# The last gated units of a gated cross-attention layer: transposed into two score banks, behind the eight high-part down products of tile 14

## The chip, the cores and the metric

One core of a Trainium2 chip runs the whole kernel. The metric is device time in microseconds (us): the median of three runs of the kernel before is 264.77 us (264.73 to 264.82).

## The reference, cut to what matters

A layer of a Flamingo-like model works on 2048 rows `x` of 256 numbers, with 1601 context rows. First comes a gated cross attention, then a gated mixture of eight low-rank experts, of which each row uses the best two:

```
x = x + tanh(g_xattn) * xattn(layernorm(x), ctx)
z = layernorm(x)
logits = z @ Wg.T + bg                      # 8 experts
gates, idx = top_k(logits, 2); gates = softmax(gates)
h = gelu(einsum('nd,erd->enr', z, W1))      # 8 x 64 hidden units
out = sum over the two: gates * 2 * einsum('enr,edr->ned', h, W2)[idx]
x = x + tanh(g_ffn) * out
```

The change lies in the last step of the expert part alone.

## The kernel before, in words

The rows are split into 16 tiles of 128 (`TILES`, so `last` is 15). The attention takes the first 200 us or so and is untouched. Then every tile passes through the same steps of the expert part, all written out by hand, with each engine's own program order and semaphores between the engines:

- `up(t)`: TensorE multiplies the normalized tile with the expert weights into two score banks: `S[0]` and `S[1]` for even tiles, `S[2]` and `S[3]` for odd ones.
- `gelu(t)` (ScalarE) writes the 512 hidden units into `hid`; `route` and `spread_gates` (VectorE) find each expert's gate.
- Gating: for most tiles `gate_hidden` (GpSimd) multiplies all units by their gates. For tiles 14 and 15 the two halves are split: the first by GpSimd (L463, semaphore `s_gated`), the second by VectorE (`gate_half`, L1459, semaphore `s_gated2`).
- `transpose_hidden(t)` (TensorE): four 128x128 transposes of the gated units into one bank: `A[1]` for odd tiles, `B` for even ones.
- `hT_high(t)` (ScalarE, L1087) copies that bank, rounded, to `hT_hi`; `hT_low(t)` (VectorE, L1409) subtracts the copy from the bank and gives `hT_lo`, the rest that rounding left.
- `down(t)` (TensorE): 12 products into `A[0]` or, for tiles 13 and 15, into `T`. For each of four groups of units three are made by `three` (L470 to L472): high by high, high by the weights' low part, low by high.
- `finish(t)` (VectorE, L1413) scales the result and adds it to `X`; SyncE stores it, two tiles at a time (L375), the last two tiles one by one (L378).

Storage is reused, so the trace shows other names: `ctx_nat` is `hid`, and `ctxT_hi` and `ctxT_lo` are `hT_hi` and `hT_lo`. On TensorE each product is a weight load (PEld) and a matmul (PE).

At the end TensorE's program reads: `down(13)`; wait for both gated halves of tile 15 and for `hT_lo` of tile 14; four transposes of tile 15's units (L861), two into `A[1]` and two into `B`; `down(14)`; the products of tile 15. Bank `B` is the one that `hT_low(14)` reads, and so the wait for it stands ahead of these transposes. ScalarE and VectorE take the last tile in two halves, each from its own bank: `hT_high_half` (L1093) and the loop at L1475. Tile 15's eight products with high units (L870, L871) wait half by half for L1093, its four with low units (L875) for L1475, and all of them for `finish(13)`, which empties `T`.

Of the kernel before, what the change touches and what calls it, by code (L numbers as in the profile page):

```python
# [24 lines left out]
ALU = mybir.AluOpType  # L25
# [6 lines left out]
P = 128  # L32
# [4 lines left out]
def flamingo_layer(nc, x, ctx_1024, g_xattn, g_ffn, Wq, bq, Wk, bk, Wv, bv, Wo, bo, Wg, bg, W1, W2, out):  # L37
# [21 lines left out]
    ET = ER // P  # L59
# [6 lines left out]
    with ExitStack() as ctx:  # L66
        def sb(name, shape, dt=F32):
            return ctx.enter_context(nc.sbuf_tensor(name, shape, dt))

        def bank(name):  # L70
            return ctx.enter_context(nc.psum_tensor(name, [P, 512], F32))

        def sem(name):
            return ctx.enter_context(nc.semaphore(name))
# [3 lines left out]
        ident = sb("ident", [P, P])  # L78
# [63 lines left out]
        w2T_hi = sb("w2T_hi", [P, ET, D], F32R)  # L142
        w2T_lo = sb("w2T_lo", [P, ET, D], F32R)
# [5 lines left out]
        def reuse(w):  # L149

            flat, b = w[:].rearrange("p a k -> p (a k)"), 2 * ER
            return (flat[:, 0:b].rearrange("p (b a n) -> p b a n", b=2, a=ET),
                    flat[:, b:b + 2 * D].rearrange("p (b a n) -> p b a n", b=2, a=DC))

        hT_hi, zT_hi = reuse(ctxT_hi)
        hT_lo, zT_lo = reuse(ctxT_lo)
# [14 lines left out]
        S = [bank(f"S{c}") for c in range(4)]  # L171
        A = [bank(f"A{c}") for c in range(2)]
        T = bank("T")
        B = bank("B")
# [48 lines left out]
        s_gelu = sem("gelu_ready"); s_gated = sem("hidden_gated"); s_gated2 = sem("second_half_gated")  # L223
        s_hT = sem("hidden_transposed"); s_hT_hi = sem("hT_hi_ready"); s_hT_lo = sem("hT_lo_ready")
        s_down = sem("down_product"); s_final = sem("final_ready"); s_out = sem("out_stored")

        def f32(ap):

            return ap.bitcast(F32)
# [5 lines left out]
        def VO_bank(n):  # L235

            return (*A, S[3], S[0])[n % 4][:, 0:D]
# [16 lines left out]
        def down_bank(t):  # L254

            return (T if t in (TILES - 3, TILES - 1) else A[0])[:, 0:D]
# [210 lines left out]
        def _(pe):  # L467
            def three(dst, lhs_hi, lhs_lo, rhs_hi, rhs_lo, first, last):

                pe.matmul(dst, lhs_hi, rhs_hi, start=first, stop=False)  # L470
                pe.matmul(dst, lhs_hi, rhs_lo, start=False, stop=False)  # L471
                return pe.matmul(dst, lhs_lo, rhs_hi, start=False, stop=last)  # L472
# [32 lines left out]
            for jc in range(DC):  # L505
                for cc in range(DC):
                    mm = pe.matmul((T, A[1])[jc][:, 0:D], wk[:, cc, jc * P:(jc + 1) * P], wq_c[:, cc, :],
                                   start=(cc == 0), stop=(cc == DC - 1))
# [5 lines left out]
            for i in range(DC):  # L514
                for cc in range(DC):
                    mm = pe.matmul(A[0][:, i:i + 1], wq_c[:, cc, i * P:(i + 1) * P], bk_col[:, cc:cc + 1],
                                   start=(cc == 0), stop=(cc == DC - 1))
# [23 lines left out]
            for u in range(DC * 4):  # L541
# [10 lines left out]
                for jc in range(DC):  # L552
                    mm = three(S[u % 4][:, 0:kn], wkq_hi[:, jc, fc * P:(fc + 1) * P],
                               wkq_lo[:, jc, fc * P:(fc + 1) * P], ctxT_hi[:, jc, k0:k0 + kn],
                               ctxT_lo[:, jc, k0:k0 + kn], jc == 0, jc == DC - 1)
# [24 lines left out]
            for jc in range(DC):  # L580
                for cc in range(DC):
                    mm = pe.matmul(A[1][:, jc * D:(jc + 1) * D], wv[:, cc, jc * P:(jc + 1) * P], woT[:, cc, :],
                                   start=(cc == 0), stop=(cc == DC - 1))
# [110 lines left out]
            for n in range(KT):  # L694
# [5 lines left out]
                for jc in range(DC):  # L700
                    mm = three(VO_bank(n)[0:k, :], ctxT_hi[:, jc, n * P:n * P + k],
                               ctxT_lo[:, jc, n * P:n * P + k], wvo_hi[:, jc, :], wvo_lo[:, jc, :],
                               jc == 0, jc == DC - 1)
# [19 lines left out]
            last = TILES - 1  # L723
# [30 lines left out]
            def down(t):  # L754

                par = t % 2
                pe.wait_ge(s_hT_hi, t + 1)
                pe.wait_ge(s_hT_lo, t + 1)
                if t == 0:
                    pe.wait_ge(s_x1, TILES)  # L760
                elif t == last - 2:
                    pe.wait_ge(s_zT_lo, TILES)
                elif t == last - 1:
                    pe.wait_ge(s_final, last - 2)
                else:
                    pe.wait_ge(s_final, t)
                for et in range(ET):
                    mm = three(down_bank(t), hT_hi[:, par, et, :], hT_lo[:, par, et, :],
                               w2T_hi[:, et, :], w2T_lo[:, et, :], et == 0, et == ET - 1)
                mm.then_inc(s_down, 1)  # L770
# [82 lines left out]
            transpose_hidden(last - 1)  # L853
            down(last - 2)

            pe.wait_ge(s_gated, TILES)
            pe.wait_ge(s_gated2, 2)
            pe.wait_ge(s_hT_lo, last)
            flat = hid[:, 1].rearrange("p e r -> p (e r)")
            for et in range(ET):  # L860
                mm = pe.transpose((A[1], B)[et // 2][:, (et % 2) * P:(et % 2 + 1) * P], flat[:, et * P:(et + 1) * P],  # L861
                                  ident[:])
                if et % 2 == 1:
                    mm.then_inc(s_hT, 1)
            down(last - 1)
            pe.wait_ge(s_final, last - 1)
            for h in range(2):
                pe.wait_ge(s_hT_hi, TILES + h)
                for et in range(2 * h, 2 * h + 2):
                    pe.matmul(down_bank(last), hT_hi[:, 1, et, :], w2T_hi[:, et, :], start=(et == 0), stop=False)  # L870
                    pe.matmul(down_bank(last), hT_hi[:, 1, et, :], w2T_lo[:, et, :], start=False, stop=False)  # L871
            for h in range(2):
                pe.wait_ge(s_hT_lo, TILES + h)
                for et in range(2 * h, 2 * h + 2):
                    mm = pe.matmul(down_bank(last), hT_lo[:, 1, et, :], w2T_hi[:, et, :], start=False,  # L875
                                   stop=(et == ET - 1))
            mm.then_inc(s_down, 1)


# [1 line left out]
        def _(act):  # L881
# [16 lines left out]
            flat = lambda w: w.rearrange("p a d -> p (a d)")  # L898
# [191 lines left out]
            def hT_high_half(h):  # L1090

                act.wait_ge(s_hT, TILES + h)
                act.activation(hT_hi[:, 1, 2 * h:2 * h + 2, :].rearrange("p a d -> p (a d)"), (A[1], B)[h][:, 0:2 * P],  # L1093
                               ACT.Copy).then_inc(s_hT_hi, 1)

            gelu(0)
# [35 lines left out]
            for h in range(2):  # L1132
                hT_high_half(h)
# [3 lines left out]
        def _(dve):  # L1137
# [40 lines left out]
            flat = lambda w: w.rearrange("p a d -> p (a d)")  # L1178
# [232 lines left out]
            def finish(t):  # L1411
                dve.wait_ge(s_down, t + 1)
                dve.scalar_tensor_tensor(out=tile_of(t), in0=down_bank(t), scalar=ffn_scale[:], in1=tile_of(t),  # L1413
                                         op0=ALU.mult, op1=ALU.add).then_inc(s_final, 1)
# [5 lines left out]
            last = TILES - 1  # L1420
# [51 lines left out]
            for h in range(2):  # L1472
                dve.wait_ge(s_hT_hi, TILES + h)
                dst, hi = (w[:, 1, 2 * h:2 * h + 2, :].rearrange("p a d -> p (a d)") for w in (hT_lo, hT_hi))
                dve.tensor_tensor(dst, (A[1], B)[h][:, 0:2 * P], f32(hi), ALU.subtract).then_inc(s_hT_lo, 1)  # L1475
            finish(last - 1)
            finish(last)

# [24 lines left out]
```

## Time and profile before

| what | us |
|---|---|
| median of three runs | 264.77 |
| profiled execution, its own time | 264.53 |
| span of the profile (first to last instruction) | 262.7 |
| TensorE matmuls busy, of the span | 256.1 |
| granted TensorE clock, share of full speed | 1.00 |

TensorE is busy in 97% of the span and its granted clock is at full speed throughout. 264.53 less 262.7 leaves 1.8 us outside the span. A busy TensorE is not one at its peak, since matmuls overlap one another: a product that takes 0.28 us is followed by the next after about 0.12 us.

### The profile page before, as it was taken

The numbers are of one execution on the slowest core, as the hardware profiler recorded it, in microseconds if no ns is written. First come the engines' busy times: TensorE is split into PE (matmuls) and PEld (weight loads), VectorE is DVE, ScalarE is ACT, GpSimd is POOL, SyncE is SP. The second block draws the span as 40 slices with busy tenths as digits, with TensorE's granted clock in tenths as the row PEclk, the third lists the DMA queues.
The fourth block names the chain that finished last, engine by engine and source line by source line (L and its number), as shares of the span: only waits on it lengthen the run. The fifth ranks groups of instructions, "written<-read, shape, count | busy, mean of one in ns | idle before, by whom it ended". The sixth has DMA issues, their size and how long they took to land.

```text
span 262.7 us, 5658 instructions
## 1 busy us (share of the span) xinstructions
PE 256.1 (97%) x2092; PEld 252.4 (96%) x2092; DVE 194.4 (74%) x472; ACT 152.0 (58%) x330; POOL 101.9 (39%) x138
## 2 busy tenths in 40 slices
PE   7899999999999999999999999999999999999995
PEld 6899999999999999999999999999998999999984
DVE  0886697897977985977788578668584596778783
ACT  3464635897566665574764664555694364555631
POOL 1021010473471373365176136238569052333220
PEclk9999999999999999999999999999999999999999
DMA  6770500100000000000000000000000011011112
GB/s 186 259 309 24 138 1 0 34 0 2 10 4 0 10 2 0 13 1 4 10 2 0 13 0 0 3 9 2 11 3 1 0 39 38 12 36 42 41 40 84
DMA packets 8131, 9.11 MB, mean 35 GB/s; under 512 B 3797, under 2 KB 6440, under 8 KB 7848
## 3 DMA queue, kind: packets, MB, share of 16 engines
q1 hardware_dynamic: 7560, 8.75, 10.1%
q8 instruction: 17, 0.28, 0.4%
q10 hardware_dynamic: 544, 0.00, 0.1%
q14 instruction: 10, 0.08, 0.1%
HBM read 5.98 MB, written 2.10 MB: 31 GB/s over the span
## 4 chain that ended last, share of the span: by engine, by line
PE 87%; DVE 3%; DMA 2%; ACT 2%; POOL 2%; issue 1%; SPq 1%; DVEq 0%; ACTq 0%; POOLq 0%
PE S L470 14%; PE S L472 13%; PE S L471 13%; PE A L470 11%; PE A L472 11%; PE A L471 10%; DMA ctx_nat<-in_ctx 2%; PE B L751 1%; PE T L720 1%; PE T L471 1%; PE T L470 1%; PE T L472 1%; PE T L572 1%; PE A L751 1%; POOL pT_lo L416 1%
## 5 line engine op out<-in xcount | busy, mean ns | idle before, releaser
L470 PE MATMUL S<-xnT_hi,KQ_hi 128*128 128x256 f32 (+1 forms) x208 | 59.0, 284 | 0.0
L472 PE MATMUL S<-xnT_hi,KQ_lo 128*128 128x256 f32 (+1 forms) x208 | 58.3, 280 | 0.0
L471 PE MATMUL S<-xnT_lo,KQ_hi 128*128 128x256 f32 (+1 forms) x208 | 58.2, 280 | 0.0
L470 PE MATMUL A<-VO_hi,pT_hi 128*128 128x258 f32 x192 | 55.4, 288 | 0.0
L472 PE MATMUL A<-VO_hi,pT_lo 128*128 128x258 f32 x192 | 54.5, 284 | 0.0
L471 PE MATMUL A<-VO_lo,pT_hi 128*128 128x258 f32 x192 | 54.3, 283 | 0.0
L416 POOL TENSOR_TENSOR pT_lo<-ctx_nat,pT_hi 128x512 fp32r<-128x512 f32 (+1 forms) x28 | 33.8, 1213 | 48.2 <-ACT pT_hi L957 48.1
L416 POOL TENSOR_TENSOR pT_lo<-sT_odd,pT_hi 128x512 fp32r<-128x512 f32 (+1 forms) x28 | 33.9, 1214 | 37.3 <-ACT pT_hi L957 37.2
L470 PEld LDWEIGHTS S<-xnT_hi,KQ_hi 128*128 128x128 f32 (+1 forms) x208 | 38.3, 184 | 0.5 <-issue 0.5
L471 PEld LDWEIGHTS S<-xnT_lo,KQ_hi 128*128 128x128 f32 (+1 forms) x208 | 38.3, 184 | 0.0
L472 PEld LDWEIGHTS S<-xnT_hi,KQ_lo 128*128 128x128 f32 (+1 forms) x208 | 38.3, 184 | 0.0
L471 PEld LDWEIGHTS A<-VO_lo,pT_hi 128*128 128x128 f32 x192 | 36.4, 190 | 0.0
L470 PEld LDWEIGHTS A<-VO_hi,pT_hi 128*128 128x128 f32 x192 | 36.4, 189 | 0.0
L472 PEld LDWEIGHTS A<-VO_hi,pT_lo 128*128 128x128 f32 x192 | 36.2, 188 | 0.0
L1218 DVE TENSOR_REDUCE max_parts<-sT_odd 128x256 f32<-128x1024 f32 (+1 forms) x12 | 26.3, 2200 | 11.3 <-ACT sT_odd L943 11.3
L1218 DVE TENSOR_REDUCE max_parts<-ctx_nat 128x256 f32<-128x1024 f32 (+1 forms) x12 | 26.2, 2190 | 7.8 <-ACT ctx_nat L943 7.8
L449 POOL TENSOR_TENSOR ctx_nat<-ctx_nat,expert_gate 128x512 f32<-128x512 f32 x14 | 14.6, 1043 | 32.1 <-DVE expert_gate L1402 32.1
L943 ACT ACTIVATE ctx_nat<-S 128x512 f32<-128x512 f32 (+1 forms) x28 | 15.5, 564 | 19.7 <-PE S L472 19.6
L943 ACT ACTIVATE sT_odd<-S 128x512 f32<-128x512 f32 (+1 forms) x28 | 15.9, 567 | 18.5 <-PE S L472 18.3
L957 ACT ACTIVATE pT_hi<-sT_odd 128x512 fp32r<-128x512 f32 (+1 forms) x28 | 16.5, 591 | 6.7 <-PE A L472 6.7
L957 ACT ACTIVATE pT_hi<-ctx_nat 128x512 fp32r<-128x512 f32 (+1 forms) x28 | 16.6, 596 | 5.3 <-PE A L472 5.2
L470 PE MATMUL S<-w1T_hi,ctxT_hi 128*128 128x260 f32 x64 | 18.5, 289 | 0.0
(198 smaller groups left out, 644.5 us busy)
## 6 DMA issues: line engine op xcount, KB each, us to landing
X<-in_x SPq DMA_DIRECT2D x2, 1024.0 KB, 10.6
out<-X SPq DMA_DIRECT2D x7, 256.0 KB, 2.0
ctx_nat<-in_ctx SPq DMA_DIRECT2D x2, 512.0 KB, 5.5
ctx_nat<-in_ctx SPq DMA_DIRECT2D x2, 256.0 KB, 3.6
w_kv<-in_L_ffn_W SPq DMA_DIRECT2D x1, 512.0 KB, 3.9
w_out<-in_L_ffn_W SPq DMA_DIRECT2D x2, 256.0 KB, 4.9
pT_lo<-pT_hi SPq DMA_DIRECT2D x8, 63.0 KB
wq<-in_L_xattn_Wq SPq DMA_DIRECT2D x1, 256.0 KB, 4.5
```

The source lines that it names most:

```text
L416: pool.tensor_tensor(piece_part(pT_lo, i), piece_part(sT[g % 2], i), f32(piece_part(pT_hi, i)), ALU.subtract).then_inc(s_pT_lo, 1)
L449: pool.tensor_tensor(hid[:, par], hid[:, par], expert_gate[:, par, :].unsqueeze(2).to_broadcast([P, E, R]), ALU.mult).then_inc(s_gated, 1)
L470: pe.matmul(dst, lhs_hi, rhs_hi, start=first, stop=False)
L471: pe.matmul(dst, lhs_hi, rhs_lo, start=False, stop=False)
L472: return pe.matmul(dst, lhs_lo, rhs_hi, start=False, stop=last)
L572: mm = pe.transpose(xn_bank(g)[:, at:at + P], xn[:, h, dc * P:(dc + 1) * P], ident[:])
L720: mm = pe.transpose(z_bank(t)[:, dc * P:(dc + 1) * P], zb[:, par, dc * P:(dc + 1) * P], ident[:])
L751: mm = pe.transpose(hidden_bank(t)[:, et * P:(et + 1) * P], flat[:, et * P:(et + 1) * P], ident[:])
L943: act.activation(piece_part(sT[g % 2], i), S[slot(g, i) % 4][0:k, 0:len(PIECES[i]) * Q], ACT.Copy).then_inc(s_copy, 1)
L957: act.activation(piece_part(pT_hi, i), piece_part(sT[g % 2], i), ACT.Copy).then_inc(s_pT_hi, 1)
L1218: dve.reduce_max(max_parts[:, s, :], sT[g % 2][:, n0:n1, :].rearrange("p n q -> p q n"), AX_X).then_inc(s_set, 1)
```

## The change

Tile 14's twelve down products are taken apart: its eight products with high units (`down_high`) are put ahead of the transposes of tile 15's units, its four with low units (`down_low`) behind them. The transposes write `S[0]` and `S[1]` in place of `A[1]` and `B`, so that they no longer wait for `hT_low(14)`; they wait for `gelu(14)` instead, the last reader of these two banks. The same products are added up in the same bank, in another order. ScalarE and VectorE read the halves from the new banks; nothing else of theirs changes.

```diff
+            pe.wait_ge(s_hT_hi, last)
+            pe.wait_ge(s_final, last - 2)
+            down_high(last - 1, range(ET))
+
+            pe.wait_ge(s_gelu, last)
+            pe.wait_ge(s_gated2, 2)
             pe.wait_ge(s_gated, TILES)
-            pe.wait_ge(s_gated2, 2)
-            pe.wait_ge(s_hT_lo, last)
             flat = hid[:, 1].rearrange("p e r -> p (e r)")
             for et in range(ET):
-                mm = pe.transpose((A[1], B)[et // 2][:, (et % 2) * P:(et % 2 + 1) * P], flat[:, et * P:(et + 1) * P],
-                                  ident[:])
+                mm = pe.transpose(S[et // 2][:, (et % 2) * P:(et % 2 + 1) * P], flat[:, et * P:(et + 1) * P], ident[:])
                 if et % 2 == 1:
                     mm.then_inc(s_hT, 1)
-            down(last - 1)
+            pe.wait_ge(s_hT_lo, last)
+            down_low(last - 1, range(ET)).then_inc(s_down, 1)
             pe.wait_ge(s_final, last - 1)
```

`down_high(t, tiles)` issues for each group of units the product with `w2T_hi` and the one with `w2T_lo`; `down_low` the one of `hT_lo` with `w2T_hi`. Tile 15's products now come from the same two functions, in their old order.

TensorE's program at the first place, before: the end of `down(13)` (into `T`), the four transposes (L861), the first products of `down(14)` (into `A0`).

```order
L472 MATMUL T<-w2T_hi,ctxT_lo 128x256
L861 MATMUL A1<-ident,ctx_nat 128x128 [waits hT_lo_ready,second_half_gated,hidden_gated]
L861 MATMUL A1<-ident,ctx_nat 128x128
L861 MATMUL B<-ident,ctx_nat 128x128 x2
L470 MATMUL A0<-w2T_hi,ctxT_hi 128x256 [waits final_ready,hT_lo_ready,hT_hi_ready]
L471 MATMUL A0<-w2T_lo,ctxT_hi 128x256
L472 MATMUL A0<-w2T_hi,ctxT_lo 128x256
```

The same place of TensorE now: behind the end of `down(13)` stand the eight high products of tile 14 (L859 and L860 by turns, of which the first two are shown).

```order
L470 MATMUL T<-w2T_hi,ctxT_hi 128x256
L471 MATMUL T<-w2T_lo,ctxT_hi 128x256
L472 MATMUL T<-w2T_hi,ctxT_lo 128x256
L859 MATMUL A0<-w2T_hi,ctxT_hi 128x256 [waits final_ready,hT_hi_ready]
L860 MATMUL A0<-w2T_lo,ctxT_hi 128x256
```

What moved there: the transposes with their three waits have gone behind the eight products, and the first of these waits for `finish(12)` and `hT_high(14)` alone. The second place, TensorE before: the end of `down(14)` and the first products of tile 15, into `T`.

```order
L470 MATMUL A0<-w2T_hi,ctxT_hi 128x256
L471 MATMUL A0<-w2T_lo,ctxT_hi 128x256
L472 MATMUL A0<-w2T_hi,ctxT_lo 128x256
L870 MATMUL T<-w2T_hi,ctxT_hi 128x256 [waits hT_hi_ready,final_ready]
L871 MATMUL T<-w2T_lo,ctxT_hi 128x256
```

And now: the last two high products of tile 14, the transposes (L878), the four low products of tile 14 (L865) and the first of tile 15.

```order
L859 MATMUL A0<-w2T_hi,ctxT_hi 128x256
L860 MATMUL A0<-w2T_lo,ctxT_hi 128x256
L878 MATMUL S0<-ident,ctx_nat 128x128 [waits hidden_gated,second_half_gated,gelu_ready]
L878 MATMUL S0<-ident,ctx_nat 128x128
L878 MATMUL S1<-ident,ctx_nat 128x128 x2
L865 MATMUL A0<-w2T_hi,ctxT_lo 128x256 [waits hT_lo_ready]
L865 MATMUL A0<-w2T_hi,ctxT_lo 128x256 x3
L859 MATMUL T<-w2T_hi,ctxT_hi 128x256 [waits hT_hi_ready,final_ready]
L860 MATMUL T<-w2T_lo,ctxT_hi 128x256
```

Between the transposes and tile 15's first high product there are now four products, where there were twelve.

## Rows read from the trace of the kernel before

**Rows 1.** The page's first line.
```profile
span 262.7 us, 5658 instructions
```

**Rows 2.** Chain that ended last, 250 to 264 us: start us, us, what.
```profile
255.87 0.61 DVE ctxT_lo L1409
256.48 0.14 issue
```

**Rows 3.** TensorE's waits from 225 us on: us in total, times, longest.
```profile
PE A L861 <- DVE ctxT_lo L1409: 1.0, 1, 1.0
```

**Rows 4.** Timeline of TensorE, 255 to 264 us: start, us, line [idle <-releaser].
```profile
255.31 0.28 PE L472 MATMUL T<-w2T_hi,ctxT_lo 128*128 128x256 f32 x1
...
256.58 0.20 PEld L861 LDWEIGHTS A<-ident,ctx_nat 128*128 128x128 f32 x2 [1.21 <-POOL ctx_nat L463]
...
257.00 0.36 PE L470 MATMUL A<-w2T_hi,ctxT_hi 128*128 128x256 f32 x1
...
257.20 0.27 PE L471 MATMUL A<-w2T_lo,ctxT_hi 128*128 128x256 f32 x1
...
258.38 0.19 PEld L870 LDWEIGHTS T<-w2T_hi,ctxT_hi 128*128 128x128 f32 x1
258.49 0.28 PE L870 MATMUL T<-w2T_hi,ctxT_hi 128*128 128x256 f32 x1
...
259.42 0.64 PE L875 MATMUL T<-w2T_hi,ctxT_lo 128*128 128x256 f32 x4
```

**Rows 5.** Timeline of ScalarE, VectorE and GpSimd, 250 to 264 us.
```profile
250.74 0.66 ACT L1074 ACTIVATE ctx_nat<-S 128x256 f32<-128x256 f32 x2 [1.32 <-DVE logits L1373]
...
254.16 0.48 DVE L1413 SCALAR_TENSOR_TENSOR X<-A,ffn_scale,X 128x256 f32<-128x256 f32 x1
...
254.39 0.58 ACT L1087 ACTIVATE ctxT_hi<-B 128x512 fp32r<-128x512 f32 x1
...
255.48 0.86 POOL L463 TENSOR_TENSOR ctx_nat<-ctx_nat,expert_gate 128x256 f32<-128x256 f32 x1 [2.11 <-DVE expert_gate L1402]
...
256.38 0.48 DVE L1413 SCALAR_TENSOR_TENSOR X<-T,ffn_scale,X 128x256 f32<-128x256 f32 x1
...
257.06 0.38 ACT L1093 ACTIVATE ctxT_hi<-A 128x256 fp32r<-128x256 f32 x1 [2.09 <-PE A L861]
257.34 0.38 ACT L1093 ACTIVATE ctxT_hi<-B 128x256 fp32r<-128x256 f32 x1
...
257.48 0.42 DVE L1475 TENSOR_TENSOR ctxT_lo<-A,ctxT_hi 128x256 fp32r<-128x256 f32 x1 [0.62 <-ACT ctxT_hi L1093]
257.82 0.41 DVE L1475 TENSOR_TENSOR ctxT_lo<-B,ctxT_hi 128x256 fp32r<-128x256 f32 x1
258.69 0.48 DVE L1413 SCALAR_TENSOR_TENSOR X<-A,ffn_scale,X 128x256 f32<-128x256 f32 x1 [0.46 <-PE A L472]
260.10 0.48 DVE L1413 SCALAR_TENSOR_TENSOR X<-T,ffn_scale,X 128x256 f32<-128x256 f32 x1 [0.93 <-PE T L875]
```

**Rows 6.** Timeline about the first tile's transposes, 201 to 203 us.
```profile
201.60 1.04 POOL L449 TENSOR_TENSOR ctx_nat<-ctx_nat,expert_gate 128x512 f32<-128x512 f32 x1
202.69 0.14 PEld L751 LDWEIGHTS B<-ident,ctx_nat 128*128 128x128 f32 x1 [0.67 <-POOL ctx_nat L449]
```

**Rows 7.** Stores on SyncE's queue in the timeline, 255 to 264 us; L378's landing times.
```profile
256.89 0.33 SPq L375 DMA_DIRECT2D out<-X  x1
259.20 1.74 SPq L378 DMA_DIRECT2D out<-X  x2
DMA to landing us min/median/max: 1.7/1.7/1.7
```

**Rows 8.** DMA in 229 to 234 us: queues; the store, KB, us to landing.
```profile
q8 instruction: 1, 0.02, 1.2%
...
out<-X SPq DMA_DIRECT2D x1, 256.0 KB, 4.2
```

**Rows 9.** DMA in 236 to 240 us: the next store.
```profile
out<-X SPq DMA_DIRECT2D x1, 256.0 KB, 2.0
```

More of the change, by code:

```diff
@@ L854, in _, with down_high, down_low @@
             down(last - 2)
+            def down_high(t, tiles):
+                for et in tiles:
+                    pe.matmul(down_bank(t), hT_hi[:, t % 2, et, :], w2T_hi[:, et, :], start=(et == 0), stop=False)
+                    pe.matmul(down_bank(t), hT_hi[:, t % 2, et, :], w2T_lo[:, et, :], start=False, stop=False)
+            def down_low(t, tiles):
+                for et in tiles:
+                    mm = pe.matmul(down_bank(t), hT_lo[:, t % 2, et, :], w2T_hi[:, et, :], start=False,
+                                   stop=(et == ET - 1))
+                return mm
+            pe.wait_ge(s_hT_hi, last)
[3 more added lines that the diff above has]
+            pe.wait_ge(s_gated2, 2)
             pe.wait_ge(s_gated, TILES)
-            pe.wait_ge(s_gated2, 2)
-            pe.wait_ge(s_hT_lo, last)
             flat = hid[:, 1].rearrange("p e r -> p (e r)")
             for et in range(ET):
-                mm = pe.transpose((A[1], B)[et // 2][:, (et % 2) * P:(et % 2 + 1) * P], flat[:, et * P:(et + 1) * P],
-                                  ident[:])
+                mm = pe.transpose(S[et // 2][:, (et % 2) * P:(et % 2 + 1) * P], flat[:, et * P:(et + 1) * P], ident[:])
                 if et % 2 == 1:
                     mm.then_inc(s_hT, 1)
-            down(last - 1)
+            pe.wait_ge(s_hT_lo, last)
+            down_low(last - 1, range(ET)).then_inc(s_down, 1)
             pe.wait_ge(s_final, last - 1)
@@ L868, in _ @@
                 pe.wait_ge(s_hT_hi, TILES + h)
-                for et in range(2 * h, 2 * h + 2):
-                    pe.matmul(down_bank(last), hT_hi[:, 1, et, :], w2T_hi[:, et, :], start=(et == 0), stop=False)
-                    pe.matmul(down_bank(last), hT_hi[:, 1, et, :], w2T_lo[:, et, :], start=False, stop=False)
+                down_high(last, range(2 * h, 2 * h + 2))
             for h in range(2):
                 pe.wait_ge(s_hT_lo, TILES + h)
-                for et in range(2 * h, 2 * h + 2):
-                    mm = pe.matmul(down_bank(last), hT_lo[:, 1, et, :], w2T_hi[:, et, :], start=False,
-                                   stop=(et == ET - 1))
+                mm = down_low(last, range(2 * h, 2 * h + 2))
             mm.then_inc(s_down, 1)
@@ L1092, in hT_high_half @@
                 act.wait_ge(s_hT, TILES + h)
-                act.activation(hT_hi[:, 1, 2 * h:2 * h + 2, :].rearrange("p a d -> p (a d)"), (A[1], B)[h][:, 0:2 * P],
+                act.activation(hT_hi[:, 1, 2 * h:2 * h + 2, :].rearrange("p a d -> p (a d)"), S[h][:, 0:2 * P],
                                ACT.Copy).then_inc(s_hT_hi, 1)
@@ L1474, in _ @@
                 dst, hi = (w[:, 1, 2 * h:2 * h + 2, :].rearrange("p a d -> p (a d)") for w in (hT_lo, hT_hi))
-                dve.tensor_tensor(dst, (A[1], B)[h][:, 0:2 * P], f32(hi), ALU.subtract).then_inc(s_hT_lo, 1)
+                dve.tensor_tensor(dst, S[h][:, 0:2 * P], f32(hi), ALU.subtract).then_inc(s_hT_lo, 1)
             finish(last - 1)
```

## Prediction

> **What bounds the kernel now.** I first read the page's head for the span, 262.7 us [rows 1]; the profiled execution's own time is 264.53 us, so 1.83 us lie outside the span, and the median of 264.77 us is 0.24 us above that execution. I make the sum inside the span and carry the difference over to the median. Next I read the chain of waits at the end of the program, since the change touches only the last 8 us. There the chain runs on VectorE through `hT_low(14)` until 256.48 us, spends 0.14 us on the hand-over [rows 2], and goes on with the four transposes of tile 15 on TensorE. From there TensorE's products follow one another up to the last `finish`. The list of TensorE's waits says the same: from 225 us on there is one alone, 1.0 us ahead of line 861 [rows 3]. So two things decide the end: when the transposes may begin, and how many products stand between them and the last one.
>
> The timeline of TensorE gives the pace [rows 4]. The last product of `down(13)` starts at 255.31. The first weight load of the transposes starts at 256.58 and the first product after them at 257.00, 0.42 us later. The second product after the transposes comes 0.20 us after the first; from then on there is one each 0.117 us (the eight from 258.49 to 259.42 take 0.93 us). A weight load starts 0.11 us ahead of its matmul (258.38 and 258.49).
>
> **The change part by part.**
>
> *The eight high products of tile 14 go ahead of the transposes.* They need `hT_high(14)`, which ends at 254.39 + 0.58 = 254.97, and `A0` emptied by `finish(12)`, which ends at 254.64 [rows 5]. Both are over when `down(13)` has issued its last product, so the eight start at 255.31 + 0.12 = 255.43, the last of them at 255.43 + 7 x 0.117 = 256.25, and the slot behind them is at 256.36. They cost nothing on the path, since TensorE stands still there until 256.58. If that cover were gone, they would cost what they cost today, 8 x 0.117 = 0.94 us. Behind the transposes they save that 0.94 us.
>
> *The transposes lose the wait for `hT_low(14)`.* What remains is GpSimd's half of the gating, which ends at 255.48 + 0.86 = 256.34 [rows 5]; VectorE's half is over by 255.87, where the chain passes to the next instruction [rows 2]. The added wait for `gelu(14)` is long met, at 250.74 + 0.66 = 251.40 [rows 5], and so banks `S0` and `S1` are free. The profile is at odds with itself on what TensorE waited for: the matmul's list names VectorE [rows 3], the weight load's row GpSimd [rows 4]. An earlier wait that only GpSimd ended shows its price: the product of 201.60 + 1.04 = 202.64 released a weight load at 202.69, 0.05 us later [rows 6]. Here the load comes 0.24 us after GpSimd's end and 0.10 us after VectorE's, so I take VectorE as the releaser. The load then starts at 256.34 + 0.05 = 256.39 in place of 256.58: 0.19 us earlier. The bounds: nothing, if GpSimd was the releaser after all and its signal needs 0.24 us here; and 0.24 us, if the load starts with GpSimd's end itself (the slot behind the eight, 256.36, forbids no more than that). I take 0.19, the row that shows the very hand-over.
>
> *The walk behind the transposes.* First low product of tile 14 at 256.39 + 0.42 = 256.81, then 257.01, 257.13, 257.24; `hT_low(14)` has ended at 256.48, so its wait costs nothing. The next slot is 257.36, for tile 15's first high product. It waits for ScalarE's copy of the first half. That copy ended at 257.06 + 0.38 = 257.44 with the transposes at their old time [rows 5], so now at 257.25, and the next engine started 0.04 us behind it (257.48): 257.29 for the weight load, whose free time is 257.36 - 0.11 = 257.25. This adds 0.04 us: the copy, until now hidden behind twelve products, is now covered by four and becomes late by this little. Its bounds are nothing, and 0.15 us if the load cannot start ahead and the full 0.11 us is paid behind it. I take 0.04: the first high product at 257.40. `finish(13)`, which empties `T`, ends at 256.86 [rows 5], earlier. Eight products follow: the low ones start at 257.40 + 8 x 0.117 = 258.34. The second half's copy (257.72 - 0.19 = 257.53) is needed at 257.87, and VectorE's halves (257.90 and 258.23 less 0.19: 257.71 and 258.04) are needed at 258.34 and 258.57. So nothing else waits. The four low products start at 258.34, against 259.42 today: 1.08 us earlier.
>
> *What the ends look like.* `finish(15)` moves with them, from 260.10 to 259.02. VectorE must have done `finish(14)` first: its bank is complete at about 257.24 + 0.30 = 257.54, VectorE is busy with the halves until 258.04, and then it takes 0.48 us [rows 5], to 258.52. Half a microsecond is left. The two last stores were issued at 259.20 and 260.61 (a group of 1.74 us whose second takes 0.33) and each landed after 1.7 us [rows 7]; now they are issued at about 258.54 and 259.53, still 1.0 us apart. The last landing and the end of the span move by the same 1.08 us.
>
> The sum: -0.94 (eight products hidden) - 0.19 (earlier transposes) + 0.04 (the copy) = -1.09; the walk, in rounded steps, gives -1.08 us, which I keep. Span 262.7 - 1.08 = 261.6, the profiled execution about 263.45, and the median 264.77 - 1.08 = **263.7 us**. With the bounds of the unknown terms this case reaches from -0.94 - 0.24 = -1.18 (263.6) to -0.94 + 0.15 = -0.79 (264.0).
>
> **The rivals.** A measurement of this kernel tells a difference from no change at about 0.2%, 0.53 us: faster means under 264.24, slower over 265.30.
>
> *GpSimd was the releaser.* The weight load's row says so [rows 4]. Then the transposes stay at 256.58, the eight products are hidden all the same, and the copy is late by the same 0.04: -0.90, 263.9 us. Against it speak the 0.05 us of rows 6. Chance 0.12.
>
> *An instruction load meets a store.* One store needed 4.2 us to land where one packet of 0.02 MB of the instruction queue ran in its time [rows 8]; the next store, with none, needed 2.0 us [rows 9]. TensorE's program is read in such blocks, and its end now runs about a microsecond earlier, so the load that today meets nothing may meet the store issued at 256.89 [rows 7]. That store would land at 261.1 in place of 258.9, harmless by itself; but the packets of one DMA engine would be about 2.2 us late, and those of the last two stores queue behind them. From 260.6 (the landing at 261.1 less about 0.5) the last two need about 0.4 each, so the last lands near 261.8 in place of 261.2: the gain shrinks by about 0.55, to 264.2 us, at the edge of what can be told. Chance 0.08, half of it within 0.2%. The Trainium skill, "Runtime: NRT & Kernel Launch", section "Instruction fetch mechanics", has the sequencer fetch 16 KiB blocks of 256 instructions by a DMA queue of its own while it runs the block before, the cost "mostly hidden". By that rule this rival costs nothing and the time is 263.7; the store of 4.2 us shows that what is hidden from TensorE need not be hidden from a store.
>
> *The hand-over moves to VectorE, and the time does not change.* If `finish(14)` or the halves came later than I walk them by more than the 0.50 us left before `finish(15)`, VectorE would set the end. To eat the gain down to under 0.53 us they would have to be 1.05 us late; their durations are rows of today and their order is unchanged, which speaks against it. About 264.4 us, chance 0.05.
>
> *Slower: the last store is the one that an instruction load meets.* One place, the store issued at 259.53; price 4.2 - 2.0 = 2.2 us [rows 8, 9]; 263.7 + 2.2 = 265.9 us. It decides from the point where the hold-up exceeds 1.08 us. Against it: the last two stores both landed after 1.7 us [rows 7], so no load holds them up today, and an earlier program end moves the loads further ahead. Chance 0.03.
>
> **How the numbers follow.** The forecast has 0.72, from 263.6 to 264.0. Faster by over 0.2%: 0.72 + 0.12 + 0.04 = 0.88; within: 0.04 + 0.05 = 0.09; slower: 0.03. The range of 8 in 10 goes from 263.5, 0.1 us below the best case for what the walk rounds, to 264.2, where the instruction load still ends.
>
> **What would show it.** In the changed profile TensorE should have eight products from 255.43 on, a gap of about 0.1 us at 256.4 ahead of the transposes with GpSimd as releaser, four products of tile 14, hardly a gap before tile 15's first, and the last `finish` at about 259.0. If the transposes still begin at 256.58, the second term is wrong; if a gap of over 0.1 us stands at 257.3, the copy is dearer than taken; if all that is as walked and the span is not 1.08 us shorter, the stores took it. I would be wrong in sign only through the stores.

## The result, and the profile after

The changed kernel takes 263.79 us (median of seven runs, 263.63 to 264.21) against 264.73 us (264.53 to 265.18) for the kernel before in the same set. The ratio is 0.9966, with a 95% interval of 0.9954 to 0.9977: 0.90 us less, between 0.61 and 1.22. The forecast was 263.7 us, and 1.08 us less.

The page's first line, and TensorE's timeline over the end (start, us, line); these rows answer to [rows 1] and [rows 4].

```profile
span 262.0 us, 5658 instructions
```

```profile
255.37 0.28 PE L472 MATMUL T<-w2T_hi,ctxT_lo 128*128 128x256 f32 x1
...
255.49 0.28 PE L859 MATMUL A<-w2T_hi,ctxT_hi 128*128 128x256 f32 x1
...
256.31 0.28 PE L860 MATMUL A<-w2T_lo,ctxT_hi 128*128 128x256 f32 x1
...
256.52 0.42 PEld L878 LDWEIGHTS S<-ident,ctx_nat 128*128 128x128 f32 x4
...
256.93 0.72 PE L865 MATMUL A<-w2T_hi,ctxT_lo 128*128 128x256 f32 x4
...
257.49 0.19 PEld L859 LDWEIGHTS T<-w2T_hi,ctxT_hi 128*128 128x128 f32 x1
257.52 0.36 PE L859 MATMUL T<-w2T_hi,ctxT_hi 128*128 128x256 f32 x1
...
257.72 0.28 PE L860 MATMUL T<-w2T_lo,ctxT_hi 128*128 128x256 f32 x1
...
258.53 0.63 PE L865 MATMUL T<-w2T_hi,ctxT_lo 128*128 128x256 f32 x4
```

The eight high products of tile 14 start between 255.49 and 256.31, in the old gap. The transposes' load follows at 256.52, the four low products at 256.93, and tile 15's first product at 257.52. This execution reached `down(13)`'s last product 0.06 us later than the one of before (255.37 against 255.31), although nothing ahead of it was changed. From here on I therefore measure from the start of that product; the **tail** is the time from there to the start of the last `finish`.

The other engines at the same place (compare [rows 5]), and SyncE's last stores with their landing times (compare [rows 7]).

```profile
255.54 0.86 POOL L463 TENSOR_TENSOR ctx_nat<-ctx_nat,expert_gate 128x256 f32<-128x256 f32 x1 [2.10 <-DVE expert_gate L1415]
...
256.99 0.66 ACT L1106 ACTIVATE ctxT_hi<-S 128x256 fp32r<-128x256 f32 x2 [1.96 <-PE S L878]
257.41 0.76 DVE L1488 TENSOR_TENSOR ctxT_lo<-S,ctxT_hi 128x256 fp32r<-128x256 f32 x2 [0.49 <-ACT ctxT_hi L1106]
...
258.08 0.48 DVE L1426 SCALAR_TENSOR_TENSOR X<-A,ffn_scale,X 128x256 f32<-128x256 f32 x1
...
259.21 0.48 DVE L1426 SCALAR_TENSOR_TENSOR X<-T,ffn_scale,X 128x256 f32<-128x256 f32 x1 [0.65 <-PE T L865]
```

```profile
258.59 1.59 SPq L378 DMA_DIRECT2D out<-X  x2
```

```profile
DMA to landing us min/median/max: 1.9/2.1/2.4
```

The tail is 259.21 - 255.37 = 3.84 us, where it was 260.10 - 255.31 = 4.79: 0.95 us shorter, and 1.08 were forecast. The stores take back some more: they landed 1.7 us after their issue before, now 2.4 us (tile 14) and 1.9 us (tile 15), and the issue of the last one took 0.46 us in place of 0.33. By the trace's packets a 16 KB instruction load that began at 258.65 and took 1.16 us kept tile 14's last packet until 260.44, where most of that store was through by 259.9. In the kernel before, this load ran from 258.49 to 259.75, in the pause between the packets of two stores (until 258.55, and from 260.03 on). So the load has hardly moved; tile 14's packets, which now begin at 259.42, have come into its time. From the start of `down(13)`'s last product to the last landing it is 6.20 us in place of 7.03: of the tail's 0.95 us, 0.83 arrive. The span is only 0.7 us shorter, as this execution began the tail 0.06 us later too.

### The profile page after: what moved, and what is told of

It reads as the page before. It is cut to its first block, busy times and chain, and to the rows that moved or that the text cites. A ratio compares the mean times of both kernels' runs of the same rounds, so it can differ in the third digit from the quotient of the medians.

```text
span 262.0 us, 5658 instructions
## 1 busy us (share of the span) xinstructions
PE 256.3 (98%) x2092; PEld 252.5 (96%) x2092; DVE 194.3 (74%) x472; ACT 152.0 (58%) x330; POOL 101.9 (39%) x138
## 4 chain that ended last, share of the span: by engine, by line
PE 89%; DMA 2%; POOL 2%; ACT 2%; DVE 2%; SPq 1%; issue 1%; ACTq 0%; POOLq 0%
PE S L470 14%; PE S L471 14%; PE S L472 14%; PE A L470 11%; PE A L472 11%; PE A L471 11%; DMA ctx_nat<-in_ctx 2%; PE B L751 1%; PE T L472 1%; PE T L470 1%; PE T L471 1%; PE T L720 1%; PE A L751 1%; PE T L572 1%; POOL pT_lo L416 1%; DVE max_parts L1231 1%
```

## The experiments

All kernels were timed in five rounds against the kernel before, which had a median of 264.60 to 264.62 us in the three sets of runs. Each text on record speaks of the profile of one execution and of the time; the tails below are from the profiles.

### The waits in another order (e1_waits_swapped)

Ahead of the transposes and ahead of tile 15's first product TensorE has more waits than its weight load carries. In the traces the load carries, at both places, the wait that stands first in the program; the rest go into a semaphore instruction of 0.05 us ahead of it.

```diff
+            pe.wait_ge(s_gated, TILES)
             pe.wait_ge(s_gelu, last)
             pe.wait_ge(s_gated2, 2)
-            pe.wait_ge(s_gated, TILES)
...
-            pe.wait_ge(s_final, last - 1)
             for h in range(2):
                 pe.wait_ge(s_hT_hi, TILES + h)
+                if h == 0:
+                    pe.wait_ge(s_final, last - 1)
```

> In the changed kernel the wait that comes last stands, at two places, in a separate instruction ahead of the weight load, while the load itself carries a wait that was met long before: GpSimd's half of the gating ahead of the transposes (load 0.105 us after the signal) and ScalarE's first copy ahead of tile 15's first product (also 0.105 us). Here the order of the waits is swapped, so that the load carries the late one. Theory (the separate instruction costs the path about 0.07 us at each place): both loads come about 0.03 to 0.04 us after their signals, and from the start of down(13)'s last product to the start of the last finish it takes 3.69 us in place of 3.84. Rival (the delay is that of the signal itself, wherever the wait stands): both loads still 0.1 us behind, 3.84 us. In the time the difference is 0.15 us at most, near what five rounds tell.

Timeline of this kernel: the last product of `down(13)`, GpSimd's half, the two loads in question, the last `finish`.

```profile
255.32 0.28 PE L472 MATMUL T<-w2T_hi,ctxT_lo 128*128 128x256 f32 x1
...
255.49 0.86 POOL L463 TENSOR_TENSOR ctx_nat<-ctx_nat,expert_gate 128x256 f32<-128x256 f32 x1 [2.10 <-DVE expert_gate L1416]
...
256.40 0.42 PEld L878 LDWEIGHTS S<-ident,ctx_nat 128*128 128x128 f32 x4
...
257.31 0.19 PEld L859 LDWEIGHTS T<-w2T_hi,ctxT_hi 128*128 128x128 f32 x1
...
259.03 0.48 DVE L1427 SCALAR_TENSOR_TENSOR X<-T,ffn_scale,X 128x256 f32<-128x256 f32 x1 [0.59 <-PE T L865]
```

GpSimd ends at 256.35 and the load comes 0.05 us later; in the changed kernel it was 256.40 and 256.52, 0.12 later. The tail is 259.03 - 255.32 = 3.71 us, as the theory says, 0.13 shorter than in the changed kernel. But the time is the same: 263.8 us (ratio 0.9968, 0.9957 to 0.9979). The DMA view of the stretch from 257 to 261.5 us, with the landing times of the last two stores behind it, says where the 0.13 went.

```profile
q8 instruction: 1, 0.02, 2.2%
...
out<-X SPq DMA_DIRECT2D x1, 256.0 KB, 3.1
out<-X SPq DMA_DIRECT2D x2, 128.0 KB, 2.4
```

```profile
DMA to landing us min/median/max: 2.1/2.4/2.6
```

By these views the store of tiles 12 and 13 needed 3.1 us, where it needed 2.0 in the changed kernel, and the two last ones 2.6 and 2.1. The trace's packets show it in detail. The load of 16 KB on the instruction queue ran from 257.95 to 259.51. Eight of the 128 packets of the store of tiles 12 and 13, a sixteenth, started from 259.50 to 260.41, the others by 258.5. Tile 15's packets began at 260.38, 0.84 us after the issue as in an undisturbed store, but went on to 261.14, where they would have ended by 260.85. Each store raises its semaphore by 16 signals as it lands: fifteen of the store of tiles 12 and 13 were there at 258.90, its last one only at 261.00, 4.1 us after the issue. The 3.1 us of the view is too low: all stores count on one semaphore, and tile 14's first signal, at 260.02, was counted as the sixteenth. From `down(13)`'s last product to the last landing it is 6.29 us, 0.09 more than in the changed kernel in spite of the shorter tail. This is the second rival of the prediction, on the store that it named and with the landing that it gave (261.1); the last landing came 2.06 us after its issue in place of 1.73, so 0.33 us late, where the rival had 0.55.

### One part alone: the banks (e2_banks_only)

```diff
+            pe.wait_ge(s_gated, TILES)
+            pe.wait_ge(s_gelu, last)
             pe.wait_ge(s_gated2, 2)
-            pe.wait_ge(s_hT_lo, last)
...
-                mm = pe.transpose((A[1], B)[et // 2][:, (et % 2) * P:(et % 2 + 1) * P], flat[:, et * P:(et + 1) * P],
-                                  ident[:])
+                mm = pe.transpose(S[et // 2][:, (et % 2) * P:(et % 2 + 1) * P], flat[:, et * P:(et + 1) * P], ident[:])
...
```

> One part alone: the transposes write S0 and S1 and no longer wait for hT_low(14), but all twelve products of tile 14 stay behind them. Theory (TensorE waited for VectorE's hT_low; without it for GpSimd): the transposes' first load comes 0.13 to 0.2 us earlier than in the kernel before, and from down(13)'s last product to the last finish it takes 4.6 to 4.66 us against 4.79: a gain of 0.15 us, not to be told from no change in the time. Rival (GpSimd was the releaser already): no earlier load, 4.79 us.

```profile
255.81 0.28 PE L472 MATMUL T<-w2T_hi,ctxT_lo 128*128 128x256 f32 x1
...
255.98 0.86 POOL L463 TENSOR_TENSOR ctx_nat<-ctx_nat,expert_gate 128x256 f32<-128x256 f32 x1 [2.10 <-DVE expert_gate L1401]
...
256.89 0.42 PEld L861 LDWEIGHTS S<-ident,ctx_nat 128*128 128x128 f32 x4 [1.01 <-POOL ctx_nat L463]
...
260.40 0.48 DVE L1412 SCALAR_TENSOR_TENSOR X<-T,ffn_scale,X 128x256 f32<-128x256 f32 x1 [0.93 <-PE T L874]
```

The load comes 1.08 us after `down(13)`'s last product began, against 1.27 before: 0.19 us earlier and 0.05 us behind GpSimd's end. The tail is 4.59 us, 0.20 shorter. So VectorE was the releaser before, and the rival that named GpSimd falls. The time, 264.55 us (0.9999, 0.9990 to 1.0008), does not show it. In this execution the whole tail stands 0.5 us later than in the one of before; 0.33 us of this shift is there at 9 us and 0.42 to 0.49 from 41 us on, so most of it comes from the first microseconds.

### The other part alone: the products (e3_products_only)

```diff
-            pe.wait_ge(s_gelu, last)
-            pe.wait_ge(s_gated2, 2)
             pe.wait_ge(s_gated, TILES)
+            pe.wait_ge(s_gated2, 2)
+            pe.wait_ge(s_hT_lo, last)
...
-                mm = pe.transpose(S[et // 2][:, (et % 2) * P:(et % 2 + 1) * P], flat[:, et * P:(et + 1) * P], ident[:])
+                mm = pe.transpose((A[1], B)[et // 2][:, (et % 2) * P:(et % 2 + 1) * P], flat[:, et * P:(et + 1) * P],
+                                  ident[:])
...
```

> The other part alone: the eight high products ahead of the transposes, which write A1 and B as before and wait for hT_low(14). Theory (the eight are hidden in the old gap, the banks bring only 0.13 us): 4.79 - 0.94 + 0.12 (the copy is late for tile 15's first product, as in the changed kernel) = 3.97 us from down(13)'s last product to the last finish; time 0.8 us under the kernel before, 0.1 above the changed one. Rival (without the new banks the transposes are held up further, the two parts need each other): the load of the transposes more than 0.1 us later than in the kernel before.

```profile
255.28 0.28 PE L472 MATMUL T<-w2T_hi,ctxT_lo 128*128 128x256 f32 x1
...
256.55 0.20 PEld L878 LDWEIGHTS A<-ident,ctx_nat 128*128 128x128 f32 x2 [0.26 <-POOL ctx_nat L463]
...
257.53 0.19 PEld L859 LDWEIGHTS T<-w2T_hi,ctxT_hi 128*128 128x128 f32 x1
...
259.24 0.48 DVE L1426 SCALAR_TENSOR_TENSOR X<-T,ffn_scale,X 128x256 f32<-128x256 f32 x1 [0.65 <-PE T L865]
```

The transposes' load stands where it stood before (1.27 us), and the tail is 3.96 us: the products alone bring 0.83 of the changed kernel's 0.95 us. The time is 263.86 us (0.9970, 0.9957 to 0.9982). The wait of 0.26 us that is left names GpSimd, although the load comes 0.24 us behind GpSimd's end. The row names the wait that the load itself carries, which is GpSimd's here as in [rows 4]; the wait for VectorE stands in the semaphore instruction ahead of it, at 256.48 here and at 256.51 in the kernel before. That is why the profile seemed at odds with itself.

### Six products ahead in place of eight (e5_six_ahead)

```diff
-            down_high(last - 1, range(ET))
+            down_high(last - 1, range(3))
...
+            down_high(last - 1, range(3, ET))
             pe.wait_ge(s_hT_lo, last)
             down_low(last - 1, range(ET)).then_inc(s_down, 1)
```

> Six of tile 14's eight high products ahead of the transposes, two behind them with the four low ones. Theory (behind the transposes TensorE has too little work to cover ScalarE's copy, by 0.12 us): the two extra products fill that gap first, so that the gap ahead of tile 15's first product is gone and the way from down(13)'s last product to the last finish is 3.96 us, 0.12 longer than in the changed kernel. Rival (no such gap, every product behind the transposes costs its 0.117 us): 4.07 us. The transposes begin when GpSimd is done in either case.

```profile
256.41 0.42 PEld L878 LDWEIGHTS S<-ident,ctx_nat 128*128 128x128 f32 x4 [0.33 <-issue]
...
257.50 0.19 PEld L859 LDWEIGHTS T<-w2T_hi,ctxT_hi 128*128 128x128 f32 x1
```

The tail is 259.22 - 255.30 = 3.92 us, 0.08 longer than in the changed kernel. The transposes' load comes 0.04 us earlier than there, 1.11 us after `down(13)`'s last product; from that load to the last `finish` it is 0.12 us longer, as the theory says. Two products behind the transposes, 0.23 us of work, cost half of that, since they first fill the gap ahead of tile 15's first product. Time 263.81 us (0.9970, 0.9958 to 0.9982).

### The instruction load moved away from the stores (e6_more_waits, e7_before_more_waits, e10_change_more_waits, e13_few_waits)

One wait that was met at the start of the program is added to the score products of the attention; the trace counts 52 more semaphore instructions on TensorE, and seven in the kernel with few.

```diff
                 bank = bank_of_slot(slot(g, i))
+                pe.wait_ge(s_ident, 1)
                 for j, n in enumerate(PIECES[i]):
```

In the kernel with swapped waits:

> The kernel with swapped waits, and in every score product of the attention one more wait of TensorE on a semaphore that was met at the start. These some 50 extra instructions cost TensorE nothing that shows, but shift the place of its program at which the last 16 KB instruction load comes, by about 3 us forward, to about 255 us, where no store moves. Theory (in the kernel with swapped waits that load, from 257.95 on, held up one DMA engine's share of the store of tiles 12 and 13 to 260.4, and behind it those of the last two stores, so that the last landed 2.06 us after its issue): now the last store lands 1.73 us after its issue, the way to the last finish stays 3.71 us, and the time is 0.3 us under the 263.8 of the kernel with swapped waits. Rival (the stores hold one another up since they stand closer, 1.07 us apart): still 2.0 us or more, 263.8.

```profile
255.33 0.28 PE L472 MATMUL T<-w2T_hi,ctxT_lo 128*128 128x256 f32 x1
...
259.04 0.48 DVE L1428 SCALAR_TENSOR_TENSOR X<-T,ffn_scale,X 128x256 f32<-128x256 f32 x1 [0.59 <-PE T L866]
```

The landing times of its last two stores, and the DMA view of 257 to 261.5 us, in which no packet of an instruction queue is left:

```profile
DMA to landing us min/median/max: 1.7/1.7/1.7
```

```profile
out<-X SPq DMA_DIRECT2D x1, 256.0 KB, 2.0
out<-X SPq DMA_DIRECT2D x2, 128.0 KB, 1.7
```

The tail is 3.71 us as in the kernel with swapped waits, all three stores land in their old times, and the time is 263.51 us (263.46 to 263.58; ratio 0.9955, 0.9941 to 0.9968). This is 0.3 us less than with the same tail and the load among the stores (263.8). In the times alone the two intervals overlap; the profiles decide it: from `down(13)`'s last product to the last landing it is 5.95 us in place of 6.29, and 1.08 less than in the kernel before. The load itself now begins at 251.85, farther forward than expected.

In the kernel before the change:

> The same extra waits in the kernel before the change: what they cost by themselves. Both theories: the same time as before within 0.1 us, way to the last finish 4.79 us, last store landing after 1.73 us, as no instruction load met a store there. If the waits slow TensorE, it shows here and is taken off the other runs.

264.62 us (0.9998, 0.9989 to 1.0007), tail 4.79 us, both last landings 1.7 us: in this kernel, whose stores met no load, the waits by themselves neither cost nor bring anything.

In the changed kernel:

> The changed kernel with the same extra waits. Theory (its last landing, 1.85 us after the issue, 0.12 more than before, and the 2.4 us of the store of tile 14 come from the instruction load at 258.65): with the load moved ahead both stores land after 1.73 us and the issue of the last one takes 0.33 us in place of 0.46; the time is 0.1 us under the changed kernel's. Rival (two stores 1.13 us apart): 1.85 us stays.

The profile shows what the theory says: both landings 1.7 us, tail 259.39 - 255.54 = 3.85 us. The time does not: 263.79 us (263.50 to 264.19), as without the waits. The tail of this execution began 0.17 us later than that of the changed kernel, more than the 0.12 us in question, so the time can't tell. Measured within the profile, from `down(13)`'s last product to the last landing, it is 6.09 us in place of 6.20.

Seven more waits in the kernel with swapped waits:

> The kernel with swapped waits, the extra waits in the score products of the last group alone: seven in place of some fifty. Theory (what counts is where the instruction load comes, not the waits): seven instructions move it by less than a microsecond, it still meets a store, one of the last stores lands late, time about 263.8. Rival (the waits themselves bring the gain, in some other way): under 263.65.

263.9 us (263.51 to 264.15), the instruction load at 258.50 in the midst of the stores, which by the view took 3.1, 2.6 and 1.9 us to land. Tail 3.71 us. The load begins 2.62 us after `down(13)`'s last product, where it was 2.63 without the seven waits: seven do not move it, and the stores meet it. The time can't carry more than that. The profiled execution, 264.15 us, began its tail 0.55 us later than the one with 52 waits, which is most of the 0.68 us between the two; within the profile the last landing comes 6.08 us after `down(13)`'s last product, against 5.95 with 52 waits and 6.29 with none. Two of the five runs, 263.51 and 263.57, lie among those of the kernel with 52 waits. That the place of the load decides, and not the waits, is shown by the landings and not by this time.

### The last store on a queue of its own (e9_other_queue)

```diff
-            for t in range(TILES - 2, TILES):
+            t = TILES - 2
...
+            act.wait_ge(s_final, TILES)
+            act.dma_start(out_rows[:, (TILES - 1) * D:TILES * D], X[:, (TILES - 1) * D:TILES * D]).then_inc(s_out, 16)
```

> The kernel with swapped waits, the store of tile 15 issued by ScalarE's queue in place of SyncE's. Theory (the last store waits for packets of earlier stores on the one DMA engine that the instruction load held up): a queue of its own need not stand behind them, so it lands some 1.75 to 1.95 us after its issue in place of 2.06, if the load stays where it was. Rival (the engine itself is what is busy, whatever the queue): 2.0 us or more.

```profile
out<-X SPq DMA_DIRECT2D x1, 256.0 KB, 3.1
out<-X SPq DMA_DIRECT2D x1, 128.0 KB, 2.7
out<-X ACTq DMA_DIRECT2D x1, 128.0 KB, 2.1
```

The landings of 3.1 and 2.7 us are counted on the shared semaphore, as above, and are too low; the last one is its own. This theory missed. The load came at the same 257.95, the last store landed 2.1 us after its issue on the other queue too, and the time is 263.85 us (0.9969, 0.9956 to 0.9981). Here the queues tell the packets of the last two stores apart: tile 14's last eight started from 260.57 to 260.86 on SyncE's queue, tile 15's last eight from 260.91 to 261.21 on ScalarE's, one behind the other. So a queue of its own does not get round the hold-up. That the two share one of the 16 DMA engines is inferred from the counts, eight of 128 packets; the trace does not say which engine moved a packet.

### All twelve products ahead of the transposes (e11_all_ahead)

The kernel with swapped and 52 more waits is the one that is changed here and in the next experiment.

```diff
             down_high(last - 1, range(ET))
+            pe.wait_ge(s_hT_lo, last)
+            down_low(last - 1, range(ET)).then_inc(s_down, 1)
...
-            pe.wait_ge(s_hT_lo, last)
-            down_low(last - 1, range(ET)).then_inc(s_down, 1)
```

> The kernel with swapped waits and more waits, but with tile 14's four low products ahead of the transposes too, so that nothing lies between the transposes and tile 15's first product. Theory (the four products behind the transposes are the cover of ScalarE's copy, which takes 0.91 us from the transposes' load to the load of tile 15's first product): the low products wait for hT_low(14), which ends 1.17 us after down(13)'s last product, and run until the transposes' load can come at about 1.65 us, 0.57 later than with the cover; then the bare 0.91 us. Tile 15's first load at 2.56 in place of 2.00, last finish at 4.28 in place of 3.72, time 264.1. Rival (four products in another order cost nothing): 3.72 and 263.5.

```profile
257.33 0.47 PEld L881 LDWEIGHTS S<-ident,ctx_nat 128*128 128x128 f32 x4
...
258.29 0.19 PEld L860 LDWEIGHTS T<-w2T_hi,ctxT_hi 128*128 128x128 f32 x1 [0.49 <-ACT ctxT_hi L1108]
```

TensorE now stands still for 0.49 us until ScalarE's copy is there, 0.96 us from load to load; the tail is 260.01 - 255.64 = 4.37 us, 0.66 longer than with the four products behind the transposes (0.57 expected). Of this, 0.61 is the later start of the transposes, 1.69 us after `down(13)`'s last product in place of 1.08: the four low products now stand ahead of them and wait 0.19 us for `hT_low(14)`. The time is 264.24 us (0.9985, 0.9976 to 0.9994): most of the gain is gone. The four products left behind are the copy's cover.

### Quarters in place of halves (e12_quarters)

The transposes go to `S[et]` one by one, ScalarE and VectorE take 128 columns at a time, and TensorE waits for each quarter.

```diff
-                mm = pe.transpose(S[et // 2][:, (et % 2) * P:(et % 2 + 1) * P], flat[:, et * P:(et + 1) * P], ident[:])
-                if et % 2 == 1:
-                    mm.then_inc(s_hT, 1)
+                pe.transpose(S[et][:, 0:P], flat[:, et * P:(et + 1) * P], ident[:]).then_inc(s_hT, 1)
...
```

> The kernel with swapped waits and more waits, and tile 15's transposed units in four banks, S0 to S3, copied and subtracted by quarters of 128 columns in place of halves. Theory (tile 15's first product still waits some 0.06 us for the half's copy and loses 0.08 more on starting anew): the first quarter is ready early, the gap goes, and the last finish comes at 3.58 us after down(13)'s last product in place of 3.72; time 0.1 us under 263.5. Rival (eight short instructions in place of four cost more than they bring, since VectorE must end four subtractions ahead of finish(14)): VectorE ends later and the last finish is not earlier than 3.72.

```profile
256.52 0.42 PEld L879 LDWEIGHTS S<-ident,ctx_nat 128*128 128x128 f32 x4
...
257.38 0.19 PEld L860 LDWEIGHTS T<-w2T_hi,ctxT_hi 128*128 128x128 f32 x1
...
257.49 0.28 PE L860 MATMUL T<-w2T_hi,ctxT_hi 128*128 128x256 f32 x1
...
257.61 0.28 PE L861 MATMUL T<-w2T_lo,ctxT_hi 128*128 128x256 f32 x1
```

The tail is 259.11 - 255.44 = 3.67 us, 0.04 less than with halves; the gap is gone (tile 15's load at 257.38, 0.86 us after the transposes' 256.52), but only a third of what I expected comes of it. The 0.08 us for starting anew was no cost of its own: with halves the second product of tile 15 follows the first by 0.17 us, but the first stands only 0.06 behind its load; with quarters it is 0.12 and 0.11, and the second product comes 0.23 us after the load in both. Time 263.54 us (0.9954, 0.9941 to 0.9968), not to be told from 263.51.

## Why the prediction was right, point by point

The likeliest case came true in direction and size: 263.7 forecast, 263.79 measured, inside the range. Two of its terms were mis-sized, and one thing was left out of its sum. That the two times lie within 0.1 us is partly luck: within the profiles the last landing came 0.83 us earlier, where 1.08 were forecast, and the median of the kernel before alone lies between 264.60 and 264.77 us in the sets of runs here.

- **Eight products hidden, -0.94.** Right. They run from 255.49 on in the old gap; alone they shorten the tail by 0.83 us (e3), which is about 0.94 less the gap ahead of tile 15's first product (0.12).
- **Transposes earlier, -0.19.** The mechanism is right: without `hT_low(14)` it is GpSimd that they wait for, and the banks alone bring 0.19 us (e2). In the changed kernel it is 0.12: the load stands 1.15 us after `down(13)`'s last product, before 1.27. I took the 0.05 us of [rows 6], where the load itself carried the wait for GpSimd. Here the load carries the wait for `gelu`, the first in the program, and the one for GpSimd stands in a semaphore instruction, which costs 0.07 us more (e1).
- **The copy late by 0.04, at most 0.15.** Mis-sized: from transposes' load to tile 15's load it is 0.97 us (256.52 to 257.49), where 0.86 would be free (e12 has it): 0.11 late. Again 0.06 of it is the semaphore instruction, as `s_final` stood ahead of `s_hT_hi`; e1 has 0.91 us. The second product follows the late first one by 0.20 us instead of 0.117 (257.52 and 257.72), but the first stands 0.03 behind its load and not the 0.11 of the walk, so this adds nothing. With the two semaphore instructions off the path (e1) the tail is 3.71 us, which is what the walk gave (259.02 less 255.31). e5 and e11 show the cover itself: more work behind the transposes fills the gap, none behind them opens one of 0.49 us.
- **VectorE's half microsecond.** Right: `finish(14)` ends at 258.56, 0.65 us ahead of the last `finish`.
- **The stores unchanged.** Wrong. I had the instruction load as a rival with chance 0.08, on the store of tiles 12 and 13, and took the load to come earlier with the end of the program. It did not (258.65, before 258.49); the stores moved onto it. In the changed kernel it met that of tile 14 (2.4 us to land), and the last one landed 0.12 us later than its issue would give. In the kernel with swapped waits it met just the store that the rival named, and took back 0.3 us. The forecast's 1.08 us is thus what the kernel gives only with both the waits swapped and the load out of the way: there it is 264.62 - 263.51 = 1.11.
- **The other rivals.** GpSimd as the former releaser fell with e2, VectorE's hand-over with the rows above. The slower case did not come; on the last store alone a hold-up was not tried.

The Trainium skill's "Runtime: NRT & Kernel Launch", section "Instruction fetch mechanics", has the cost of crossing into the next 16 KiB block "mostly hidden". For TensorE the traces agree: in the kernel before, the load ran from 258.49 to 259.75, and the eight products from 258.49 to 259.42 kept their 0.117 us [rows 4]. What is hidden from TensorE is not hidden from a store: e6 against e1, 0.3 us.

## What to carry to other kernels

Look for a gap that waits on one input and fill it with work whose inputs are all there, but leave behind the wait as much work as the next hand-over lasts: here four products of 0.117 us were a little too few, and with none (where they also waited 0.19 us for their own input) the tail was 0.66 us longer. Where an instruction has more waits than it can carry, let it carry the one that comes last, which at the two places here meant to write it first (about 0.07 us at each). At the end of a kernel a gain on the engines has to pass through the stores, so read their landing times too, and not the last `finish` alone.

## What the runs showed of the hardware

- A 16 KB instruction load holds up a sixteenth of a store, eight of its 128 packets, which start only as the load ends (259.50 and 259.51 in e1); that this is the share of one DMA engine is inferred from the count. 128 KB stores landed after 1.7 us without a hold-up and 1.9 to 2.7 with one. 256 KB stores landed after 2.0 to 2.2 us without one; in the three kernels where the load ran among their packets (e1, e9, e13) the last of their 16 signals came after 3.9 to 4.2 us, though the view has 3.1. The store of 4.2 us in the kernel before [rows 8] looks the same: fifteen signals by 230.93, the last at 233.14. Some fifty instructions that cost TensorE nothing moved the load by 3.9 to 6.6 us (from 258.65 to 254.77, from 257.95 to 251.85, from 258.49 to 251.86), so this queue serves TensorE's program.
- The first microseconds differ from execution to execution of unchanged code. TensorE's first four transposes in the kernel before, and in the one with the banks alone:

```profile
4.14 0.60 PE L484 MATMUL S<-ident,ctx_nat 128*128 128x128 f32 x4
```

```profile
4.21 1.09 PE L484 MATMUL S<-ident,ctx_nat 128*128 128x128 f32 x4
```

Of such differences up to 0.6 us are still there at 255 us (`down(13)`'s last product starts at 255.31 before, at 255.81 with the banks alone, at 255.88 with few waits). That is why effects of 0.1 us were read here from distances within one profile and not from times. What makes these transposes longer in some executions stays open.
